# The second token group's tail of the first FFN, moved into the first four rounds of the attention

## What was changed

B's tail leaves the block of the first FFN. Its buffers are allocated so that they outlive that block. GpSimd issues B's 16 gathers at the head of the attention, behind its memsets, and it now does B's mixture (16 scalings and 2 additions in place of ScalarE's and VectorE's) and B's last normalization step. The rest of quarter k of B stands between the steps of rounds 1 and 2 (k = 0) and of rounds 2 to 4 (k = 1), in banks that the attention's projections and outputs also use. The addition of the attention's bias row to the residual is cut in three. A's second quarter is moved a few blocks forward. The attention projects batches 4 to 7 from B's columns, from round 2 on.

```diff
+class Tail:
+
+    def __init__(self, R, got):
+        self.R, self.got, self.gathered = R, got, R.gathered
+
+    def gather(self, nc, rows):
+        R = self.R
+        for t in range(R.n):
+            for k in range(2):
+                nc.gpsimd.indirect_dma_start(out=self.got[:, t, k, :], out_offset=None, in_=rows,
+                                             in_offset=bass.IndirectOffsetOnAxis(ap=R.pos[:, t, k:k + 1], axis=0))\
+                    .then_inc(self.gathered[t // 2], 16)
+
+    def mixture(self, nc, pool, k, first_done):
+        R = self.R
+        for m in range(2 * k, 2 * k + 2):
+            pool.wait_ge(self.gathered[m], 64)
+        own = slice(k * TC, (k + 1) * TC)
+        for t in range(k * TC, (k + 1) * TC):
+            for h in range(2):
+                last = nc.gpsimd.tensor_scalar(self.got[:, t, h, :], self.got[:, t, h, :], R.pr[:, t, h:h + 1], None, ALU.mult)
+        last.then_inc(first_done, 1)
+        pool.wait_ge(first_done, k + 1)
+        last = nc.gpsimd.tensor_tensor(self.got[:, own, 0, :], self.got[:, own, 0, :], self.got[:, own, 1, :], ALU.add)
+        return last
...
+    mid = top.enter_context(ExitStack())
+    sb, _, sem = alloc(mid)
+    second_got = sb("got0B", [P, NT // 2, 2, C])
+    abel_b, base_b = sb("abel_b", [P, NT // 2, C]), sb("base_b", [P, NT // 2, C])
+    z1 = sb("z1", [P, NT, 1])
+    moeT = [sb(f"moeT{u}", [P, CH]) for u in range(2)]
+    zs = [sb(f"zs{u}", [P, TC, 1]) for u in range(2)]
+    gt = [sb(f"gt{u}", [P, TC, 1]) for u in range(2)]
+    dn = [sb(f"dn{u}", [P, TC, C]) for u in range(2)]
+    stats2, mv2 = sb("stats2", [P, TC, 6]), sb("mv2", [P, TC, 2])
+    vo, ro = sb("vo", [P, 2, TC]), sb("ro", [P, 2, TC])
+    eos_out = [sem(f"eos_out0{u}") for u in range(3)]
+    moe_set, moeT_ready, moeT_done, rot_ready, zs_ready, dn_done, gt_done = (
+        sem(k) for k in ("moe_set", "moeT_ready", "moeT_done", "rot_ready", "zs_ready", "dn_done", "gt_done"))
+    vo_set, vo_done, ro_set, xs_ready, x2T_ready, x2T_done = (
+        sem(k) for k in ("vo_set", "vo_done", "ro_set", "xs_ready", "x2T_ready", "x2T_done"))
+    tail = Tail(routes[1], second_got)
...
             route_gather(nc, first, yd[0])
+            for q in range(2):
+                columns_split(q)
             for i in range(len(PAIRS) - 3, len(PAIRS)):
                 pool.wait_ge(eos_out[i % 3], 16 * (i // 3 + 1))
-            route_gather(nc, second, yd[1])
-            for q in range(2):
...
-                if j in (34, 40):
-                    mixture_turned((j - 34) // 6)
-                if j in (36, 43):
-                    rotated((j - 36) // 7)
+                if j in (34, 38):
+                    mixture_turned((j - 34) // 4)
+                if j in (36, 41):
+                    rotated((j - 36) // 5)
                 if j == 42:
                     turned_back(0)
             turned_back(1)
-            mixture_turned(2)
-            rotated(2)
-            mixture_turned(3)
-            turned_back(2)
-            rotated(3)
-            turned_back(3)
...
-                if j in (32, 38):
-                    weighted_first((j - 32) // 6)
-                if j in (35, 41):
-                    mixture_copied((j - 35) // 6)
-                if j in (38, 45):
-                    mix_share((j - 38) // 7)
-                if j == 40:
-                    root(0)
+                if j in (32, 36):
+                    weighted_first((j - 32) // 4)
+                if j in (35, 39):
+                    mixture_copied((j - 35) // 4)
+                if j in (38, 43):
+                    mix_share((j - 38) // 5)
+                if j in (40, 45):
+                    root((j - 40) // 5)
                 if j == 43:
                     columns_out(0)
-            root(1)
             columns_out(1)
-            weighted_first(2)
-            mixture_copied(2)
-            mix_share(2)
-            weighted_first(3)
-            mixture_copied(3)
-            root(2)
-            columns_out(2)
-            mix_share(3)
-            root(3)
-            columns_out(3)
...
-                if j in (33, 39):
-                    mixture((j - 33) // 6)
-                if j in (37, 44):
-                    mixed((j - 37) // 7)
-                if j == 39:
-                    rows_mixed(0)
-                if j == 41:
-                    rows_out(0)
-            rows_mixed(1)
-            rows_out(1)
-            mixture(2)
-            mixed(2)
-            rows_mixed(2)
-            mixture(3)
-            rows_out(2)
-            mixed(3)
-            rows_mixed(3)
-            rows_out(3)
-            v.wait_ge(x2T_done, Q)
-
-
-    sb, _, _ = alloc(top)
-    wgs = sb("wgs", [P, E])
+                if j in (33, 37):
+                    mixture((j - 33) // 4)
+                if j in (37, 42):
+                    mixed((j - 37) // 5)
+                if j in (39, 44):
+                    rows_mixed((j - 39) // 5)
+                if j in (41, 46):
+                    rows_out((j - 41) // 5)
+            v.wait_ge(x2T_done, 2)
...
+            tail.gather(nc, yd[1])
+            for k in range(2):
+                tail.mixture(nc, pool, k, mixed_first).then_inc(moe_set, 1)
+
+            def add_rows(first, end):
+                x = xs_all[:, first:end, :]
+                nc.gpsimd.tensor_tensor(x, x, bc(add_row[:], 1, end - first), ALU.add).then_inc(row_added, 1)
+
             pool.wait_ge(row_used, 1)
-            nc.gpsimd.tensor_tensor(xs_all[:], xs_all[:], bc(add_row[:], 1, NT), ALU.add).then_inc(row_added, 1)
-
+            add_rows(0, NT // 2)
             for k in range(2):
+                u, rows = k, xs_all[:, (2 + k) * TC:(3 + k) * TC, :]
+                pool.wait_ge(ro_set, k + 1)
+                for t in range(TC):
+                    last = nc.gpsimd.tensor_scalar(rows[:, t, :], dn[u][:, t, :], mv2[:, t, 0:1], ro[:, u, t:t + 1],
+                                                   ALU.subtract, ALU.mult)
+                last.then_inc(xs_ready, 1)
                 own_ = slice(k * CH, (k + 1) * CH)
                 x = xT_all[:, (2 + k) * CH:(3 + k) * CH]
+                pool.wait_ge(x2T_done, 3 + k)
                 nc.gpsimd.tensor_copy(yTh[:, own_], x).then_inc(yT_ready, 1)
                 pool.wait_ge(yT_ready, 2 * k + 1)
                 nc.gpsimd.tensor_tensor(yTl[:, own_], x, yTh[:, own_].bitcast(F32), ALU.subtract).then_inc(yT_ready, 1)
+                add_rows((2 + k) * TC, (3 + k) * TC)
...
+            def mixture_turned(k):
+                pe.wait_ge(moe_set, 3 + k)
+                pe.wait_ge(proj_used, 11 + 4 * k)
+                for t in range(TC):
+                    last = nc.tensor.transpose(x_ps[0][:, t * P:(t + 1) * P], second_got[:, k * TC + t, 0, :], ident[:])
+                last.then_inc(moeT_ready, 1)
+
+            def rotated(k, banks):
+                pe.wait_ge(moeT_done, 3 + k)
+                for t in range(TC):
+                    last = nc.tensor.matmul(banks[t // 2][:, t % 2 * (P + 1):(t % 2 + 1) * (P + 1)],
+                                            moeT[k][:, t * P:(t + 1) * P], rot[:], start=True, stop=True)
+                last.then_inc(rot_ready, 1)
+
+            def turned_back(k):
+                pe.wait_ge(xs_ready, 3 + k)
+                for t in range(TC):
+                    last = nc.tensor.transpose(x_ps[2][:, t * P:(t + 1) * P], xs_all[:, (2 + k) * TC + t, :], ident[:])
+                last.then_inc(x2T_ready, 1)
...
+                if i in (1, 2):
+                    mixture_turned(i - 1)
+                if i == 3:
+                    pe.wait_ge(proj_used, 19)
+                    pe.wait_ge(max_added, 6)
+                    rotated(1, (x_ps[0], x_ps[2]))
+                if i in (2, 4):
+                    pe.wait_ge(max_added, 2 * i)
+                    turned_back(i // 2 - 1)
...
+                if i == 1:
+                    pe.wait_ge(proj_used, 12)
+                    rotated(0, (x_ps[0], x_ps[1]))
                 if 4 * i + 8 < PROJ:
+                    if i in (2, 4):
+                        pe.wait_ge(x2T_done, 2 + i // 2)
+                    if i == 3:
+                        pe.wait_ge(dn_done, 4)
                     if i >= 1:
...
+                if i in (1, 2):
+                    mixture_copied(i - 1)
+                if i in (2, 4):
+                    columns_out(i // 2 - 1)
                 powers(i - 1, 3)
+                if i == 3:
+                    mix_share(1)
                 powers(i - 1, 4)
                 if i == B - 2:
                     second_root(nc, act, routes[0], 1)
                 high(4 * i + 8)
                 powers(i - 1, 5)
+                if i == 1:
+                    mix_share(0)
                 if i + 1 in whole:
                     value_rows(i + 1, 1)
                 outputs(i - 1, 0)
                 powers(i - 1, 6)
+                if i == 3:
+                    root(1)
```

(103 more changed lines are left out.)

8 lines of the change are left out of this document (3 added, 5 removed).

## What the kernel has to compute

```python
x = _layernorm(x + conv(x))
# first FFN
xn = norm(x) * ln_g + ln_b
abel = gelu(xn @ abel_w + abel_b)
wdense = softmax over the top 2 of (xn @ gate_w + gate_b)
h = gelu(xn @ w1[e] + b1[e]);  eo = h @ w2[e] + b2[e]      # 8 experts
moe = sum_e wdense[e] * eo[e]
nonabel = moe @ (expm(gens[0]) @ expm(gens[1]) @ expm(gens[2]))
g = sigmoid(concat(abel, nonabel) @ mix_w + mix_b)
x = _layernorm(x + x + abel * (1 - g) + nonabel * g)
# attention, 16 heads of 8 channels, 256 tokens per batch, 8 batches
qkv = x @ qkv_w.T + qkv_b
out = softmax(q @ k.T * 8 ** -0.5) @ v
x = _layernorm(x + out @ proj_w.T + proj_b)
# second FFN: top 2 of 8 experts, silu(x @ W1) * (x @ W2) @ W3
```

## Baseline

| profile of the kernel before | |
|---|---|
| time of the profiled execution | 769.04 us |
| its span in the profile | 767.2 us |
| PE (TensorE matmul) busy | 530.9 us (69%) |
| DVE (VectorE) busy | 532.9 us (69%) |
| ACT (ScalarE) busy | 413.9 us (54%) |
| POOL (GpSimd) busy | 210.0 us (27%) |
| mean granted TensorE clock | 0.801 |

### Its profile

One profiled execution on the slowest core, in us unless ns is written; L12 is line 12 of the kernel. 1 busy time (PEld: TensorE's weight loads), 2 busy tenths in 40 slices (PEclk: granted clock), 3 DMA queues, 4 the chain that ended last, 5 costly groups with the idle time before them and its releaser, 6 DMA issues. The chain is left out here.

```text
span 767.2 us, 14477 instructions
## 1 busy us (share of the span) xinstructions
PE 530.9 (69%) x5186; PEld 439.8 (57%) x5186; DVE 532.9 (69%) x1210; ACT 413.9 (54%) x909; POOL 210.0 (27%) x195
## 2 busy tenths in 40 slices
PE   5457766764675679999862267888868976898720
PEld 3346655654565679889861244455545545898720
DVE  2998999899999356466652558788887606656634
ACT  5485677678784345457752334677765343333320
POOL 1031113113116726205307160000000160345243
PEclk9567887687686969999995567999988558999975
DMA  8344454844455223113201040000000011233222
GB/s 252 86 134 139 127 154 114 241 124 127 145 160 157 79 77 91 46 55 107 68 25 51 4 165 0 2 1 2 1 2 2 6 49 43 76 114 112 63 76 58
DMA packets 98891, 63.96 MB, mean 83 GB/s; under 512 B 57218, under 2 KB 89476, under 8 KB 98692
## 3 DMA queue, kind: packets, MB, share of 16 engines
q1 hardware_dynamic: 94564, 54.12, 24.7%
q0 software_dynamic: 4256, 8.92, 3.8%
HBM read 40.33 MB, written 22.68 MB: 82 GB/s over the span
## 5 line engine op out<-in xcount | busy, mean ns | idle before, releaser
L1879 DVE TENSOR_REDUCE mx<-s_ps 128x2 f32<-128x512 f32 x128 | 82.5, 687 | 30.0 <-PE s_ps L1633 29.9
L1816 ACT ACTIVATE pt<-st_ps 128x512 f32<-128x512 f32 x128 | 69.8, 600 | 39.2 <-PE st_ps L1643 38.4
L344 POOL DMA_INDIRECT xd<-xs_all,r_posA x32 | 39.0, 1220 | 160.7 <-DVE r_posA L328 151.6
L1278 ACT ACTIVATE hid<-up,wblk 128x128 f32<-128x128 f32 x184 | 52.8, 374 | 46.3 <-PE up L1177 46.3
L638 ACT ACTIVATE tap<-cst_s,par 128x328 f32<-128x328 f32 x128 | 72.6, 661 | 3.8 <-DVE par L1003 3.8
L645 ACT ACTIVATE rest<-rest,par 128x264 f32<-128x264 f32 x128 | 53.9, 506 | 32.0 <-DVE rest L950 32.0
L626 POOL TENSOR_TENSOR kst<-kst 128x504 f32<-128x504 f32 x16 | 16.4, 1028 | 185.4 <-DVE kst L877 185.4
L1633 PE MATMUL s_ps<-kf,qf 32*128 32x256 f32 x256 | 35.9, 359 | 30.1 <-DVE mx L1879 26.4
L1377 DVE COPY wblk<-wslab 128x1156 f32 x46 | 37.0, 811 | 22.9 <-issue 13.4
L809 PE MATMUL yps<-AT,xn 128*32 128x64 f32 x1024 | 29.0, 300 | 34.0 <-ACT cfS L657 34.0
L1177 PE MATMUL up<-xsT,wblk 128*128 128x128 f32 x368 | 52.2, 288 | 0.0
(11 more groups left out here) (364 smaller groups left out, 1373.8 us busy)
## 6 DMA issues: line engine op xcount, KB each, us to landing
kd<-kst SPq DMA_DIRECT2D x16, 512.0 KB, 2.9
xc<-in_x_coarse SPq DMA_DIRECT2D x16, 512.0 KB, 4.4
yd<-eos SPq DMA_DIRECT2D x44, 128.0 KB, 1.9
xsb<-xd SPq DMA_DIRECT2D x20, 256.0 KB, 3.6
wslab<-in_w SPq DMA_DIRECT2D x8, 578.0 KB
dW<-kd SPq DMA_DIRECT2D x16, 256.0 KB, 3.3
wslab<-in_w SPq DMA_DIRECT2D x1, 3072.0 KB, 9.9
xd<-zero_t SPq DMA_DIRECT2D x2, 1472.0 KB, 11.1
```

The lines of the kernel that those rows point to most:

```text
L344: nc.gpsimd.indirect_dma_start(out=rows, out_offset=bass.IndirectOffsetOnAxis(ap=R.pos[:, t, k:k + 1], axis=0), in_=x[:, R.first + t, :], ...
L1278: nc.scalar.activation(hid[j % 2][:, k, :], up_ps[j % 2][:, k * P:(k + 1) * P], ACT.Gelu, bias=wblk[j % 4][:, 2 * DF + k:2 * DF + k + 1]). ...
L1816: nc.scalar.activation(pt[h % 8][:].rearrange("p t q -> p (t q)"), st_ps[k][:], ACT.Exp, scale=SCALE)\
L1879: nc.vector.tensor_reduce(mx[:, :, h:h + 1], s_ps[k][:].rearrange("p (t k) -> p t k", t=2), AX, ALU.max).then_inc(s_used, 1)
```

## A guess before measuring

The prediction took a chain from engine to engine, not one engine, to bound the kernel between A's last columns and the attention. Removing it and adding the returning work gave 770 - 35 + 9 + 4 + 3 = 751 us, range 743 to 760 us.

## Timing with the edit

Change in run time: -2.8%.

The kernel with the change took 747.15 us (median of 4 runs, 743.6 to 749.48) beside 768.94 us (766.76 to 770.35) before: a ratio of 0.9715, 95% interval 0.9666 to 0.9764. Measured once more, on a chip where the kernel before took 766.73 us, it took 746.47 us, ratio 0.9725 (0.9681 to 0.9768). The forecast was 751 us, with 743 to 760 us as its range.

The account below looks back on a forecast made before the run.

Parts of the forecast that it names:

- The gap: Between the copy of A's last columns and the attention's first matmul: attention starts near 407 us, 35 us removed.
- VectorE, 9 us, nearly all on the path: Inside the attention: rows, statistics, difference and small passes, some 4.5 us per quarter, add 9 us, nearly all on the path.
- ScalarE, 4 us: Inside the attention: two 512-column copies and two 1.28 us table loads per quarter; half shows, 4 us for both quarters.
- GpSimd hidden: Head of the attention: 5 us memsets, 20 us gathers, some 6 us mixture end before the middle of round 1, hidden.
- TensorE and bank waits, 3 us: Inside the attention: TensorE's turns and rotations and the new waits for banks add some 3 us.
- The terms of the return: Work coming back inside the attention: 9 us VectorE, 4 us ScalarE, 3 us TensorE and bank waits, 16 us added.
- The rival: Rounds 2 and 4: projections of batches 4 to 7 wait 10 us each for GpSimd; 771 to 774 us, chance of slower 0.02.

## Looking back

### Why the forecast of 751 us held, and which of its terms did not

**The main cause.** The change is faster because the chain of B's tail, in which each engine waited for the next, no longer stands between the first FFN and the attention: the attention's first matmul starts at 406.54 us in place of 441.96 us. Of these 35.4 us, 31.4 us are the gap behind the copy of A's last columns (36.92 us before, 5.56 us after). The other 4.1 us lie ahead of it; some 2 us of them are A's own tail, which now ends sooner behind the last blocks, and the rest is no more than traces with the same code differ by. 16.1 us come back in eight half rounds of the attention, those of rounds 1 to 4 (88.13 us against 72.05 us; a half round runs from one negation of the maxima to the next). With all steps of the moved tail shrunk and every handover kept, those half rounds took 77.0 us and the kernel 735.49 us, a ratio of 0.9629 to the kernel before against 0.9715 and 0.9725 for the change whole: in the traces 11.1 of the 16.1 us are the moved work and its effects, and 5.0 us stay with the handovers.

**The gap.** The prediction had the attention start near 407 us and 35 us removed. It started at 406.54 us. This step was right, and it is the largest. That it came out to half a microsecond is luck: in six other traces of kernels with the same code up to there the attention began at 405.97 to 410.04 us, so 32 to 36 us are removed. (The prediction put all 16 gathers into the gap; three of them began ahead of it, from 401.77 us on, and 13 in it. The sum does not use this.)

**VectorE, 9 us, nearly all on the path.** The size was nearly right, 8.2 us, by two errors that cancel: a row pass takes 345 ns and not the mean of 516 ns, which was drawn up by one group of four in 3.02 us, and the small passes come to 1.25 us for a quarter and not to 0.6 us. The slow group ran at 420.72 us of the kernel before, while GpSimd gathered and split columns beside it. With these passes shrunk alone the eight half rounds fell by 4.2 us in the trace, with the clock higher in the two that hold the row passes; the kernel as a whole (ratio 0.9712) did not stand apart from the change. That some of them are on the path is seen in the trace; that nearly all are is not shown.

**ScalarE, 4 us.** Half of ScalarE's 5.1 us of table loads and of its four copies of 512 columns was to show. For the loads this was too much. With both square roots replaced by copies, the loads gone, the kernel took 747.13 us (ratio 0.9775, against 0.9725 with them), and the eight half rounds 87.72 us against 88.13 us. The half round with the first pair of loads took 13.23 us without them and 13.24 us with them, so ScalarE had slack there; the one behind the second pair fell by 1.0 us, and that is all that shows. What the four copies cost, 0.58 us each, was not tried alone. The Trainium skill's page "ScalarE: Activation LUTs", section "What ACT_TABLE_LOAD costs", gives 1283 ns for a load, and the trace agrees at 1.28 us. It puts a drain of about 1380 ns on top, and the trace does not show it: ScalarE's pass before the load ended at 499.95 us, the load ran from 499.96 us, and the root began at 501.26 us.

**GpSimd hidden.** This step was wrong in part. The prediction had GpSimd's gathers and mixture done in time and put its work beside the others at no cost. It was in time: TensorE turned quarter 0 at 442.39 us, right behind its own values, and the projections of batches 4 to 7 waited 0.5 us at most for split columns. But its arithmetic was not free. While GpSimd splits B's first columns and adds the bias row to their tokens, VectorE's two passes that negate the maxima take 0.95 and 1.22 us in place of 0.18 and 0.19 us, and 0.52 and 1.21 us beside the same work for the second quarter. Over the eight half rounds the longer passes come to 3.6 us. With GpSimd's arithmetic shrunk alone, but for the splits, the second of these passes was back at 0.19 us, the two half rounds were 1.03 us shorter each at the same clock of 1.00, and the eight took 85.40 us, 2.7 us less. The kernel as a whole (ratio 0.9711) did not stand apart from the change. The Trainium skill's page "SBUF — State Buffer", section "SBUF: two separate sides", says that VectorE and GpSimd share a port pair, which one instruction holds whole while the other stands still, where VectorE's has two inputs in SBUF or runs in a mode that uses both ports. The trace agrees: the passes of 0.95 and 1.22 us end at 470.59 and 471.85 us, GpSimd's beside them at 470.56 and 471.80 us, and the maxima read from PSUM keep their 1.29 us for two beside GpSimd.

**TensorE and bank waits, 3 us.** This term was too small in these traces, and it left out the clock. With all passes of the tail shrunk, one half round alone still took 12.53 us against 8.87 us before the change, at a clock of 0.73. In the kernel after, TensorE waited 2.33 us for the banks that hold B's rotated second quarter, and the granted clock fell to half behind this pause. Stretches of 2 us (length, busy us of PE, PEld, DVE, ACT and POOL, granted clock, DMA share, GB/s):

```profile
488.00:490.00 2.00, 0.00 (x0) 0.00 (x0) 2.00 (x6) 1.24 (x3) 0.00 (x0) 1.00 0.00 0
490.00:492.00 2.00, 1.82 (x17) 1.46 (x17) 0.36 (x3) 0.00 (x0) 0.00 (x0) 0.79 0.00 0
492.00:494.00 2.00, 2.00 (x11) 1.25 (x11) 1.96 (x6) 1.49 (x3) 0.00 (x0) 0.50 0.01 4
494.00:496.00 2.00, 2.00 (x24) 0.59 (x16) 1.74 (x6) 1.46 (x3) 0.00 (x0) 0.50 0.00 0
496.00:498.00 2.00, 2.00 (x16) 1.70 (x12) 1.93 (x11) 0.00 (x0) 0.00 (x0) 0.50 0.03 8
498.00:500.00 2.00, 1.40 (x12) 0.77 (x11) 1.97 (x7) 1.89 (x5) 0.00 (x0) 1.00 0.00 0
```

TensorE does nothing from 488 to 490 us while VectorE takes one pair of maxima and then the rotated quarter out. From 492 to 498 us its clock is at 0.50, which is 1.2 GHz, and it is busy all the time; at 498 us it is back at 2.4 GHz. This half round took 12.83 us against 8.87 us before. But the pause does not bring the lower clock each time: in the second trace of the same kernel it was as long, the clock stood at 1.00 for 8 us behind it, and fell behind a later pause of 2.46 us. Of four traces with a pause of 2.33 or 2.34 us there, two have the fall right behind it; of two with 1.83 and 1.84 us, one. With VectorE's step moved ahead of one pair of maxima the pause fell from 2.3 to 1.0 us and the half round from 12.45 to 11.01 us; 1.2 us of this were gained before the clock fell in either trace. The kernel took 744.11 us with the step moved and 746.47 us without, which is within the intervals. Before the change six of the eight half rounds ran at 1.00, after it four in the first trace and two in the second, and what one fall costs was seen in a half round with equal work: 11.52 us at 0.85 against 9.97 us at 1.00.

The terms of the return came to 16 us in the forecast and to 16.1 us in the trace, but not for the reasons given, so their agreement is luck: of ScalarE's table loads about 1 us showed, and the longer VectorE passes beside GpSimd (2.7 us less with GpSimd's arithmetic shrunk, 2.1 us of them at an equal clock) and TensorE's pauses and lower clock came in their place. The rival, late GpSimd handovers in rounds 2 and 4 at 10 us each, did not come. (Its time of 771 us is 770 - 35 + 16 + 20, so the 16 us are part of what is given back and not on top of it; the 774 us have no working.) How the 16.1 us divide between VectorE, GpSimd, ScalarE's copies, TensorE's own turns, the pauses and the clock is not settled to better than a microsecond or two, since the clock falls in other half rounds from one run to the next.

### What to carry to other kernels

A chain that goes from engine to engine with all of them waiting is worth moving into a loop, even one whose engines are 73% to 89% busy: 31 us of chain cost 16 us there. Price the return not only by the busiest engine's passes: look for pauses of TensorE that the new handovers make, since a pause of 2 us can have 6 us at half the clock behind it, and for GpSimd arithmetic that meets small SBUF passes of VectorE. Take results out of a borrowed bank as soon as they are there, ahead of the consumer's own next step: in the trace this gained 1.2 us, though it did not show in the medians.

### What the runs showed of the hardware that was not expected

- The clock often falls behind TensorE's pauses of some 2 us, and not each time. Behind the same pause of 2.33 us it stood at 0.50 from 492 to 498 us in one trace of the change, and at 1.00 from 488 to 496 us in another. It can fall behind a shorter one too. In that second trace it was at 0.50 from 470 to 472 us; between 467 and 470 us TensorE had waited 1.46 us for VectorE, whose two negating passes had been stretched to 0.96 and 1.22 us. In the half rounds that begin with those stretched passes the clock was below 1.00 in 6 of 10 (two in each of five traces), and in none of 4 where GpSimd's arithmetic was shrunk; a few cases, not a law. The Trainium skill's page "TensorE: Matmul & The Clock Gate", section "HAM oscillation — how this bites in real kernels", tells of waits within a kernel that return TensorE to its lower clock; the traces agree in part, as the pause of 2.33 us had 6 us at 0.50 behind it in one and none in another.
- One fall of the clock lengthened a half round of equal work from 9.97 to 11.52 us, by more than the 1.03 us that GpSimd's addition of the bias row cost in such a half round. Single traces of such a kernel have to be compared half round by half round, with the clock beside each.
- When GpSimd was the last engine in the first FFN's block, the attention's first matmul came 2.97 us after GpSimd's last split ended (403.57 to 406.54 us), and 2.96 or 2.97 us in the six other traces with this code; before, when ScalarE's copy came last, it was 0.54 us (441.42 to 441.96 us). What these 2.4 us are was not tried.
